# Sixteen-head causal attention on halves of the partitions, with reordered maxima, values and projections

## What was changed

- Three parts per element in place of four (low by low is left out), so that a unit with its maximum rows fits into 64 partitions. Even units stand on partitions 0 to 63, odd ones on 64 to 127; products contract over 64 rows.
- A "max" step is cut into "open" and "max", one product group each, and scores of unit u alternate one for one with those of unit u+1. Query blocks go from long to short.
- The causal mask is a bfloat16 product over 64 rows, so two products instead of one.
- All maxima of the first unit come before its scores. Values (copied by ScalarE instead of VectorE) and the second projections stand among them. ScalarE makes the high parts of the cuts.
- The mask is made first on GpSimd; the memsets cover 32 partitions of each half instead of the upper 64.
- Scores use three banks instead of two; attend has one bank instead of two, the exponentials four buffers instead of three.
- For the last unit, heads 2 and 3 are loaded a second time on partitions 0 to 63, and its scores alternate between the halves.

```diff
+    def maxima(u, G):
+        jobs = []
+        for qb in range(4 * G + 3, 4 * G - 1, -1):
+            for first in (range(4) if G else range(0, 4, 2)):
+                jobs += [("open", u, qb, first), ("max", u, qb, first)]
+        return jobs
...
+    def score(u, G, queue):
+        nonlocal late, waiting
+        total, given, n = len(queue), 0, (4 * G + 4) * 4
+        for kb in range(4 * G + 4):
+            for h in (range(4) if u < units - 1 else (0, 2, 1, 3)):
+                steps.append(("scores", u, G, kb, h))
+                given += 1
+                while queue and (total - len(queue)) * n < total * given:
+                    measure(queue)
+                turn_due()
...
+    fillers = []
+    for j in range(8):
+        fillers += [("value", 2 * j), ("value", 2 * j + 1), ("project", 8 + j)]
+    steps += fillers[:LEAD]
+    del fillers[:LEAD]
+    pairs = maxima(0, 0) + maxima(0, 1)
+    total, n = len(fillers), len(pairs) // 2
+    for done in range(1, n + 1):
+        measure(pairs)
+        measure(pairs)
+        while fillers and (total - len(fillers)) * n < total * done:
+            steps.append(fillers.pop(0))
...
+    HALF, PARTS, PTS = 64, 3, 4
+    DATA = PARTS * HD
...
+    scores_in = [m.T[0], m.T[1], m.O[1]]
+    TN = len(scores_in)
+
+    def rows_of(u, h=0):
+
+        return (0, 0) if u == U - 1 and h >= 2 else (u // 2 % 2, u % 2 * HALF)
...
+                    h = first + second if qb < 4 else first
+                    queries = r(QS[i][half, qb // 4, h, qb % 4 * P:(qb % 4 + 1) * P])
+                    lo, hi = (0, L) if qb < 4 else (second * GRP, L if second else GRP)
+                    at_ = second * GRP if qb < 4 else 0
+                    ends = hi == L
+                    last = nc.tensor.matmul(out[:, at_ + lo:at_ + hi], queries, r(KS[i][half, h, lo:hi]), start=True, stop=not ends)
+                    if ends:
+                        for j in range(2):
+                            last = nc.tensor.matmul(out[:, at_ + L - P:at_ + L], unit[half, j, :], mask[half, j, :],
+                                                    start=False, stop=(j == 1))
...
-                    last = nc.tensor.matmul(out[:, s0:GRP], r(KS[u % 3][:, h, kb * P:(kb + 1) * P]), r(QS[u % 3][:, G, h, s0:GRP]),
+                    last = nc.tensor.matmul(out[:, s0:GRP], r(KS[i][half, h, kb * P:(kb + 1) * P]), r(QS[i][half, G, h, s0:GRP]),
                                             start=True, stop=(kb < 4 * G))
                     if kb >= 4 * G:
-                        last = nc.tensor.matmul(out[:, s0:s0 + P], r(mask[:, :]), r(unit[:, :]), start=False, stop=True)
+                        for j in range(2):
+                            last = nc.tensor.matmul(out[:, s0:s0 + P], mask[half, j, :], unit[half, j, :], start=False, stop=(j == 1))
                     last.then_inc(scored, 1)
```

More of the change, by code:

```diff
@@ L1223, in attn0_order @@
 def attn0_order(units):
[L1225 to L1244, removed]
+    TURN_AFTER, LEAD = (20, 6), 6
+    steps, late, waiting, turns = [], [], None, []
+    def maxima(u, G):
[4 more added lines that the diff above has]
+        return jobs
@@ new lines, in measure, with turn_due @@
+    def measure(queue):
+        job = queue.pop(0)
+        steps.append(job)
+        if not any(x[1:3] == job[1:3] or x[2] // 4 == job[2] // 4 and x[1] == job[1] for x in queue):
+            turns.append([TURN_AFTER[job[2] // 4], ("turn", job[1], job[2] // 4)])
+    def turn_due(all_of_them=False):
+        for x in turns:
+            x[0] -= 1
+        while turns and (all_of_them or turns[0][0] <= 0 and steps[-1][0] != "open"):
+            steps.append(turns.pop(0)[1])
+    def score(u, G, queue):
[8 more added lines that the diff above has]
+                turn_due()
+            due, late = late, []
+            for step in due:
+                steps.append(step)
+                if step[0] == "den":
+                    late.append(("spread", step[1]))
+            if waiting is not None:
+                steps.append(("attend",) + waiting)
+                if waiting[2] == 4 * waiting[1] + 3:
+                    steps.append(("save", 2 * waiting[0] + waiting[1]))
+                    late.append(("den", 2 * waiting[0] + waiting[1]))
+            waiting = (u, G, kb)
+        while queue:
+            measure(queue)
@@ new lines, in attn0_order @@
+    fillers = []
[10 more added lines that the diff above has]
+            steps.append(fillers.pop(0))
+        if done == n // 2:
+            turn_due(True)
@@ L1245, in attn0_order @@
     for u in range(units):
-        queue = upper if u == 0 else maxima(u + 1) if u + 1 < units else []
-        given, taken, pace = 0, 0, 1.1 if u else 2.8
         for G in range(2):
[L1249 to L1270, removed]
@@ L1271, in attn0_order @@
-        steps += queue
+            score(u, G, maxima(u + 1, G) if u + 1 < units else [])
     last = 2 * units - 1
@@ L1283, in stage_attn0 @@
     at += 21248
[L1284 to L1288, removed]
+    QS = [m.sb(f"attn0_q{i}", [P, 2, G4, GRP], F32, at + i * 16384) for i in range(2)]
+    at += 2 * 16384
+    KS = [m.sb(f"attn0_k{i}", [P, G4, S], F32, at + i * 16384) for i in range(2)]
+    at += 2 * 16384
+    PT = [m.sb(f"attn0_pt{i}", [P, G4, GRP], F32, at + i * 8192) for i in range(PTS)]
     cut = [m.sb(f"attn0_cut{i}", [P, 2, GRP], F32, at + i * 4096) for i in range(6)]
-    at += 3 * 8192
+    at += PTS * 8192
     OS = [m.sb(f"attn0_sums{i}", [P, GRP], F32, at + i * 2048) for i in range(2)]
@@ L1297, in stage_attn0 @@
     at += 4096
[L1298 to L1301, removed]
+    causal = m.sb("attn0_causal", [HALF, 2, P], F32, at)
+    mask = m.sb("attn0_mask", [P, 2, P], BF16, at + 1024)
+    unit = m.sb("attn0_unit", [P, 2, P], BF16, at + 1536)
+    at += 2048
     m_high = [m.sb(f"attn0_max_high{i}", [16, P], F32, at + i * 512) for i in range(2)]
@@ L1346, in load @@
             def load(u):
[L1348 to L1351, removed]
+                it, b = u // B, u % B
+                i, low_row = rows_of(u)
+                if u >= 4:
+                    sp.wait_ge(scored, score_of[("scores", u - 4, 1, QB - 1, G4 - 1)] + 1)
+                    spare = low_row + DATA + 2
+                    sp.dma_start((QS[i][low_row + DATA:spare, :, :, :]), (QS[i][spare:spare + 2, :, :, :])).then_inc(stacked[u % 4], 16)
                 rows = slice(it * G4 * HD, (it + 1) * G4 * HD)
[L1353 to L1356, removed]
+                for p, (q_half, k_half) in enumerate(((0, 0), (0, 1), (1, 0))):
+                    part = slice(low_row + p, low_row + DATA, PARTS)
+                    q = d["attn0_q"][q_half, rows, b * S:(b + 1) * S]
+                    k = d["attn0_k"][k_half, rows, b * S:(b + 1) * S]
                     for G in range(2):
-                        sp.dma_start((QS[i][part, G, :, :]), (q.rearrange("(h p) (g n) -> g p h n", p=HD, n=GRP)[G])).then_inc(stacked[i], 16)
-                    sp.dma_start((KS[i][part, :, :]), (k.rearrange("(h p) n -> p h n", p=HD))).then_inc(stacked[i], 16)
+                        sp.dma_start((QS[i][part, G, :, :]), (q.rearrange("(h p) (g n) -> g p h n", p=HD, n=GRP)[G])).then_inc(stacked[u % 4], 16)
+                    sp.dma_start((KS[i][part, :, :]), (k.rearrange("(h p) n -> p h n", p=HD))).then_inc(stacked[u % 4], 16)
             def store_done(upto):
@@ L1366, in max_row, with load_late, max_row_late @@
                 sp.wait_ge(max_cut, 2 * (2 * u + G + 1))
-                for row, part in ((HD * 4, m_high), (HD * 4 + 1, m_low)):
-                    sp.dma_start((QS[u % 3][row:row + 1, G, :, :].rearrange("p h (b q) -> p (h b) q", q=P)),
+                i, low_row = rows_of(u)
+                for row, part in ((low_row + DATA, m_high), (low_row + DATA + 1, m_low)):
+                    sp.dma_start((QS[i][row:row + 1, G, :, :].rearrange("p h (b q) -> p (h b) q", q=P)),
                                  part[G][:, :]).then_inc(max_rows[G], 16)
+            def load_late():
+                rows = slice((U - 1) // B * G4 * HD, ((U - 1) // B + 1) * G4 * HD)
+                b = (U - 1) % B
+                for p, (q_half, k_half) in enumerate(((0, 0), (0, 1), (1, 0))):
+                    part = slice(p, DATA, PARTS)
+                    q = d["attn0_q"][q_half, rows, b * S:(b + 1) * S].rearrange("(h p) (g n) -> g p h n", p=HD, n=GRP)
+                    k = d["attn0_k"][k_half, rows, b * S:(b + 1) * S].rearrange("(h p) n -> p h n", p=HD)
+                    for G in range(2):
+                        sp.dma_start(QS[0][part, G, 2:4, :], q[G][:, 2:4, :]).then_inc(stacked_late, 16)
+                    sp.dma_start(KS[0][part, 2:4, :], k[:, 2:4, :]).then_inc(stacked_late, 16)
+            def max_row_late(G):
+                for row, part in ((DATA, m_high), (DATA + 1, m_low)):
+                    sp.dma_start(QS[0][row:row + 1, G, 2:4, :].rearrange("p h (b q) -> p (h b) q", q=P),
```

(147 more changed lines are left out.)

36 lines of the change are left out of this document (7 added, 29 removed).

## The computation

```python
def _L0_attn_ref(x, Wq, Wkv, Wo):
    B, S, D, H = (2, 512, 256, 16)
    MASK_VAL = -50000.0
    b, sl, d = x.shape
    h = H
    hd = d // h
    scale = hd ** (-0.5)
    q = x @ Wq
    kv = x @ Wkv
    k, v = jnp.split(kv, 2, axis=-1)
    ...
    dots = jnp.einsum('bhid,bhjd->bhij', q * scale, k)
    causal = jnp.tril(jnp.ones((sl, sl), dtype=bool))
    dots = jnp.where(causal, dots, MASK_VAL)
    attn = jax.nn.softmax(dots, axis=-1)
    out = jnp.einsum('bhij,bhjd->bihd', attn, v).reshape(b, sl, d)
    return out @ Wo
```

## The kernel as it stood

| | us |
|---|---|
| median of 3 runs (3151.99 to 3158.55) | 3154.18 |
| profiled execution, its time / its span | 3162.94 / 3161.2 |
| TensorE busy / VectorE busy / ScalarE busy, whole span | 2875.9 / 1825.0 / 1575.4 |
| 360 to 400 us: TensorE / VectorE / ScalarE busy | 37.85 / 24.70 / 20.66 |
| 580 to 600 us: TensorE / VectorE / ScalarE busy | 18.84 / 0.94 / 10.52 |

### Its profile

How to read it: one execution, slowest core, us unless ns; L and a number is a source line. 1 busy time by engine, 2 the same in 40 slices (tenths; PEclk the granted TensorE clock), 3 DMA queues, 4 the chain that set the end, 5 groups by cost and what they waited for, 6 DMA issues and landing times. The chain is left out here.

```text
span 3161.2 us, 50878 instructions
## 1 busy us (share of the span) xinstructions
PE 2875.9 (91%) x17739; PEld 2105.7 (67%) x17741; DVE 1825.0 (58%) x4505; ACT 1575.4 (50%) x3841; POOL 455.9 (14%) x807
## 2 busy tenths in 40 slices
PE   7988999899999999858799999987999999969996
PEld 4746666565777777435577777764577777759995
DVE  5556555256677775786677777445577777440002
ACT  4502555435666662554566666333466666313331
POOL 4460000001111110000000000000011111015553
PEclk8988999899999999878899999998999999969998
DMA  4453221056434431003622221003644444325554
GB/s 124 122 164 68 56 56 29 3 173 206 142 115 147 143 108 41 1 21 100 185 64 88 69 87 52 19 2 132 212 141 143 132 142 128 126 94 180 184 181 134
DMA packets 251734, 340.83 MB, mean 108 GB/s; under 512 B 28573, under 2 KB 186397, under 8 KB 251344
## 3 DMA queue, kind: packets, MB, share of 16 engines
q1 hardware_dynamic: 233098, 277.13, 28.9%
q0 software_dynamic: 18384, 60.44, 6.2%
HBM read 263.83 MB, written 73.21 MB: 107 GB/s over the span
## 5 line engine op out<-in xcount | busy, mean ns | idle before, releaser
L2394 ACT ACTIVATE cond_p<-cond_p,cond_negm 128x128 f32<-128x128 f32 (+7 forms) x768 | 593.1, 775 | 402.3 <-DVE cond_negm L2425 401.7
L2375 PE MATMUL ps_o<-cond_pt,cond_v 128*64 128x256 f32 (+1 forms) x3840 | 479.0, 371 | 5.0 <-DVE attn_out L2461 0.5
L2355 PE MATMUL ps_s<-cond_k_high,cond_q_high 128*128 128x512 f32 (+5 forms) x1152 | 440.0, 388 | 17.8 <-PEq L1844 10.4
L2425 DVE CUSTOM_DVE_ANT_0 cond_p<-ps_s,cond_side,cond_null_scores 128x128 f32<-128x128 f32 (+7 forms) x512 | 403.5, 811 | 29.7 <-PE ps_s L2356 23.4
L2356 PE MATMUL ps_s<-cond_k_both,cond_q_both 128*128 128x512 f32 (+5 forms) x1152 | 394.8, 344 | 0.0
L2375 PEld LDWEIGHTS ps_o<-cond_pt,cond_v 128*64 128x64 f32 x3840 | 237.6, 136 | 180.7 <-issue 90.2
L2365 PE MATMUL ps_t<-ident,cond_p 128*128 128x128 f32 x2304 | 349.1, 281 | 6.9 <-ACT cond_pt L2399 4.8
L2365 PEld LDWEIGHTS ps_t<-ident,cond_p 128*128 128x128 f32 x2304 | 250.2, 141 | 106.5 <-issue 78.0
L1524 ACT ACTIVATE attn_pt<-ps_t 128x512 f32<-128x512 f32 (+3 forms) x384 | 173.3, 490 | 247.3 <-PE ps_t L1485 176.8
L2355 PEld LDWEIGHTS ps_s<-cond_k_high,cond_q_high 128*128 128x128 f32 x1152 | 220.4, 191 | 41.9 <-issue 18.3
L2333 POOL COPY cond_rb<-cond_rinv 128x256 f32<-128x256 f32 x192 | 77.1, 402 | 1156.9 <-DVE cond_rinv L2451 1156.9
(11 more groups left out here) (494 smaller groups left out, 4823.8 us busy)
## 6 DMA issues: line engine op xcount, KB each, us to landing
mqa_q_halves<-cond_q_cut SPq DMA_DIRECT2D x96, 512.0 KB, 4.8
cond_q_both<-mqa_q_halves SPq DMA_DIRECT2D x384, 128.0 KB, 3.1
cond_q_high<-mqa_q_halves SPq DMA_DIRECT2D x192, 128.0 KB, 3.0
cond_side<-in_fside_16xSxS SPq DMA_DIRECT2D x32, 512.0 KB, 7.1
cond_side<-in_fside_16xSxS SPq DMA_DIRECT2D x32, 448.0 KB, 5.6
cond_side<-in_fside_16xSxS SPq DMA_DIRECT2D x32, 384.0 KB, 5.2
cond_side<-in_fside_16xSxS SPq DMA_DIRECT2D x32, 320.0 KB, 4.7
attn_q<-attn_q_halves SPq DMA_DIRECT2D x64, 128.0 KB
```

Source lines behind the costliest of these rows:

```text
L2355: nc.tensor.matmul(out, c32(a.Q1[i][:, h, s * P:(s + 1) * P]), c32(a.K1[:, keys]), start=True, stop=False)
L2375: last = nc.tensor.matmul(sums[u % ON][h * HD:(h + 1) * HD, s0 * P:2 * P], a.V[:, b * QB + kb, :], PT[c % PT_SLOTS][:, (2 * h + s0) * P:(h ...
L2394: nc.scalar.activation(p, p, ACT.Exp, bias=negm[u % SMALL][:, r:r + 1], scale=-1.0, accum_out=rsum[u % SMALL][:, r:r + 1]).then_inc(exped, 1)
L2425: nc.vector.tensor_tensor_reduce(out=probs(u, r, 0, q + 1), in0=m.S[k % 2][:, row_offset(L):row_offset(L) + L], in1=toep_back(u, h, L) if ...
```

## A guess before measuring

TensorE was taken to bind, busy 37.85 of 40 us; six steady units save 48, the first about 35, the last 3 to 5, preparation about even: together 87 us, giving 3067 us, 8 times in 10 between 3030 and 3112.

## On the chip

Run time stayed within half a per cent, down by 0.36%.

The changed kernel takes 3142.94 us (median of 20 runs, 3129.16 to 3157.65), the kernel before 3154.12 us (median of 20); the ratio is 0.9964, 95% interval 0.9953 to 0.9976. It is faster by 11 us, where 87 us were forecast.

A forecast was written before the change was run, and what follows sets the result against it.

The forecast's parts named there:

- That the two halves of the rows work at once: Sixteen-head attention: scores of one unit and maxima of the next overlap on different row halves, nearly removing maxima from TensorE's time.
- The preparation is about even: Steps before the first exponential: about 0 change, values and second projections fill the load wait, first unit's maxima precede its scores.
- Six steady units, 8 us less each: Six attention units between first and last: 32 us each, 8 less than before, saving 48 us together.
- "before": Steady attention unit in the kernel before: each 40 us holds one unit, TensorE busy 37.85 us of it.
- the after: Steady unit after: TensorE 37.85 less 12 for maxima, plus 64 mask products at 0.06, about 30; with handoffs 32 us.
- The first unit, 35 us less: First attention unit, taken as about 80 us before: loses its own upper maxima and is paired too, saving about 35 us.
- The last unit, 3 to 5 us less: Last attention unit, placed on both halves of the rows: saves 3 to 5 us.
- The rival: Attention: row halves do not overlap, maxima stay, doubled mask products cost about 4 us a unit, 3185 us; chance of slower 0.10.

## Afterwards

### Why the prediction was wrong

The direction was right and the size was not: 3067 us forecast, 3142.94 us measured, outside the range. The main cause is the preparation, the steps up to the first exponential, which took 34 us longer where the forecast put nothing: some 20 us of them came back when two waits for transfers were taken away (ratio 0.9898 instead of 0.9964). The second cause is the clock in the steady units.

**That the two halves of the rows work at once** was inferred, and it held. Score and maximum start 0.01 us apart, and a pair of them takes 0.43 us at the full clock, where a pair on one half took 0.73 us. The Trainium skill (TensorEngine Tiling (Array Packing), Key Properties) says that different tiles can load weights and multiply in parallel; the trace agrees. When neighbouring units were placed on the same half for four of the seven pairs, with the order of all steps kept, the kernel took 3255.45 us (2.8% above the kernel before), and the units without overlap took 58 to 75 us instead of 37 to 45 us; the larger part of that is half clock and not the lost overlap, since by an estimate from that run such a unit would take 42 to 44 us at full clock.

**"The preparation is about even"** is the step that failed most, and the main cause of the small gain. From the stage's begin to the first exponential it took 100.3 us instead of 66.5 us: 34 us lost. The forecast took the values and second projections to fill the wait for loads. But only six of these 24 steps stand ahead of the first maximum in the step list; TensorE issued them by about 216 us, waited 11.87 us for the first load, and ran at half its clock from about 221 to 241 us. The stores of the second projections stood behind four loads that kept the DMA engines full until about 260 us. In the kernel before, all values and the second projections filled that same wait, nearly all of it at full clock; its windows there (TensorE's busy time is the second number, its granted clock the last but two):

```profile
220.00:230.00 10.00, 10.00 (x31) 5.61 (x31) 6.19 (x11) 0.00 (x0) 0.53 (x1) 1.00 0.70 192
230.00:240.00 10.00, 8.36 (x27) 4.28 (x26) 7.43 (x12) 0.00 (x0) 0.00 (x0) 0.95 0.81 306
```

Putting all 24 steps ahead alone left the time where it was (ratio 0.9959 to the kernel before, where the changed kernel has 0.9964), since a store behind the loads then held ScalarE 32.8 us; postponing loads alone did not help either (0.9982). With both edits, so that neither wait was left, the kernel took 3124.64 us, ratio 0.9898, which is 21 us given back; in its profile the preparation took 80.2 us. The other 14 us against the kernel before go with all of a unit's maxima ahead of the scores, now products on one half of the rows with a granted clock near 0.5; this part was not isolated.

**Six steady units, 8 us less each**: 33 us were measured instead of 48 us. The "before" was misread: a unit took 44 us, not 40 us, as its 50 ScalarE instructions against 44 in 40 us would have told. The term of the sum that failed is the after: 38.2 us on average instead of 32 us. The mechanism was right, for with the waits of the preparation removed, a unit at full clock throughout took 34.65 us. So of the 6.2 us a unit that were missed, 2.65 us are there at full clock too: TensorE was busy 32.55 us in that unit, where the forecast had about 30. The larger part is the clock: before, 1.00 through the six units; after, 0.90, with 48 of 229 us at half. Six units at 34.65 us would take 208 us; they took 229.4 us, 21 us more. If 48 us at half the clock do the work of 24 us at full clock, that alone accounts for it (an estimate; TensorE was busy nearly all through these stretches). The forecast priced every product at full clock.

**The first unit, 35 us less**: 30 us. The number is near by luck: its 68 us before were taken for 80 us, so that 45 us were forecast for it after, and it took 38 us.

**The last unit, 3 to 5 us less**: nothing (40.6 and 40.8 us). The clock was at half for 24 us of the unit before and for 30 us after. With each of its score products issued three times the clock stayed full and the unit took 37.3 us, in spite of the added work.

**The rival**, no overlap and 3185 us, did not come about; made by force for four pairs it cost more than it said, 3255.45 us, because the serial products ran at half the clock for much of the time as well.

The sum in the two profiles is +34, -30, -33, 0 and +1, 28 us less in the stage, where 87 us were forecast. The medians differ by 11 us; over the 20 runs of the changed kernel the time goes with the mean granted clock, 3129.16 us at 0.941 and 3154.22 us at 0.932, so that the profiled run was one of the better ones.

What stays open is what brings the clock down at the start of a steady unit. Doubling the score products there did not stop it (ratio 0.9971), and it is not the stack loads alone: four of the eight stretches had none (a DMA share of 0.02 or less), and in the run with doubled products a load ran beside TensorE at full clock.

### What to carry to other kernels

When work is moved, ask what it used to hide: here the values and projections had covered a load, and the load came out again as idle time, followed by a stretch at half clock. A change that takes work from the binding engine must be priced at the clock that the engine will then get; products on half of the rows, one behind another, were the bad case here, with 75 us at half clock in one unit. And a queue is an order: postponing a load, or moving the work ahead of it, helped here only when neither the stores nor the maximum rows stood behind a load.

### What the runs showed of the hardware

- Products on one half of the rows, issued one after another with TensorE busy 75.00 of 75 us, ran at a granted clock of 0.50 in two units (in two others the mean was 0.66 and 0.71). Pairs on both halves ran mostly at 1.00, with a mean of 0.90 over the six steady units. The Trainium skill (TensorE: Matmul & The Clock Gate, What's actually happening) names two states, 1.2 and 2.4 GHz; the windows here agree, 0.50 and 1.00 with mixtures where they cross.
- A stack load of 1.5 MB onto 16 partitions per transfer, 3 apart, moved 130 to 144 GB/s with the DMA engines full; the loads of the kernel before, 2 MB onto 16 partitions 4 apart, moved 211 GB/s at a share of 1.03. At these rates three quarters of the bytes take no less time. No run varied the spacing alone. The Trainium skill (SBUF — State Buffer, Door 1: The DMA port swizzle) gives the port from the partition number. By it 16 partitions 4 apart put two on each of eight ports, and 3 apart put three on the fullest: an estimate of two thirds of the rate, 141 GB/s from 211. The trace agrees in size, with 130 to 144 GB/s. A window of the loads in the kernel before:

```profile
220.00:224.00 4.00, 4.00 (x17) 2.96 (x17) 1.70 (x4) 0.00 (x0) 0.53 (x1) 1.00 1.03 211
```
